# A graph layer on one core: destinations added ahead of the residual, silu ahead of the mean's high part, GpSimd's low part between its two gathers

## The chip, the cores and the metric

The kernel runs on one core of one Trainium2 chip. The time is that of one execution on the device in microseconds (us), the median of several runs. Three runs of the kernel before gave 3488.51 to 3489.52 us, with a median of 3489.03 us.

## What is computed

One layer of a graph network over 50000 nodes of 256 values and 75000 edges (sorted by their source), with a residual and a second normalization. All is float32.

```python
h = concatenate([x[row], x[col]])                      # per edge: source row, destination row
msgs = silu(h @ W1.T + b1) @ W2.T + b2
agg = segment_sum(msgs, row) / (cnt + 1e-08)           # mean over the edges of a node
gi = agg @ w_ih.T + b_ih;  gh = x @ w_hh.T + b_hh      # split in three: r, z, n
r = sigmoid(i_r + h_r);  z = sigmoid(i_z + h_z);  n = tanh(i_n + r * h_n)
x_new = (1 - z) * n + z * x
y = gamma * (x_new - mean) / sqrt(var + 1e-05) + beta
out = layernorm(x + y)
```

## The kernel before

A first stage makes two tables in DRAM: `xa_rows`, x times the source half of W1 (kept as a high and a low part), and `xb_rows`, x times the destination half. It also sorts the edges into a table of slots. Between that and the end runs the stage that the change touches: 391 tiles of 128 nodes. No tile has more than 256 edges here (`rounds <= FAST`, two rounds of 128), so each engine takes the branch that calls `run`.

`run(eng, stages, lo, hi)` writes out one engine's instruction order by hand. At step c it goes through its list of pairs (offset, stage) and issues the stage for tile c + offset. The first steps and the last ones stand alone, and the steps between form a loop of six tiles. An engine takes its list strictly in that order and waits at a semaphore until the tile is there. A product in high precision takes two parts: ACT copies a value to a rounded high part, VectorE subtracts this from the value for the low part, and TensorE multiplies both.

The path of one tile's messages:

- GpSimd: `fetch_slot` (L1260, one tile in three, `sb_slot`) and `gather` (L1268, two indirect DMAs from `xb_rows` into `sb_got`, two tiles ahead).
- TensorE: `spread_sources` (L959, L960), at step c for tile c + 1, spreads the source rows over the edges into a bank.
- VectorE: `add_destinations` (L1107) adds `sb_got` to that bank and writes `sb_pre`. Before the change it stands first in VectorE's list with offset 0.
- ACT: `silu` (L1027 and L1030) makes `sb_msg_h` and `sb_msg` from `sb_pre`, behind `mean_high`, `x_high` and `copy_sel_t` before the change.
- GpSimd: `message_low` (L1281) subtracts the two and writes `sb_msg_l`.
- TensorE: `sum_messages` (L970, L971) sums the messages per node.

The path of the mean behind it, for the tile before: `number` and `inverse` on VectorE (L1161 to L1166), `scale_sum` on ACT (L1066, `sb_mean`), `transpose_mean` on TensorE (L979), `mean_high` on ACT (L1014, `sb_mh`), `mean_low` on VectorE (L1093, `sb_ml`), and `input_gates` on TensorE (L985 to L987 with `split_product`, L930). The gates follow: `gates` on ACT (L1037, `sb_trz`), `reset_gate` and `candidate_input` on VectorE (L1123 `sb_u_sb`, L1130), `candidate` on ACT (L1061), `differ` on GpSimd (L1275, `sb_diff`), `gated_difference` and `new_state` on VectorE (L1136 `sb_zd`, L1142 `sb_xn`), the moments (L1154) and GpSimd's `arguments` and `roots` (L1296, L1301), then `add_beta` (L1184, `sb_xbeta`) and `residual` (L1192, `sb_o_sb`).

TensorE's order in a step is: `transpose_mean` (c-1), `hidden_gates` (c), `input_gates` (c-1), `sum_messages` (c), `spread_sources` (c+1), `hidden_candidate` (c), `transposes` (c+2).

Of the kernel before, what the change touches and what calls it, by code (L numbers as in the profile page):

```python
# [36 lines left out]
NT = -(-N // P)  # L37
# [7 lines left out]
FAST = 2  # L45
# [22 lines left out]
def build(nc, x, src, dst, W1, b1, W2, b2, w_ih, w_hh, b_ih, b_hh, gamma, beta, out):  # L68
    ctx = ExitStack()
    with ctx:  # L70
# [86 lines left out]
        with ExitStack() as tmp:  # L157
            def tb(name, shape, dt):
                return tmp.enter_context(nc.sbuf_tensor("sb_" + name, shape, dt))
# [17 lines left out]
            with nc.Block() as block:  # L177
# [60 lines left out]
                @block.tensor  # L238
                def _(pe):
                    pe.wait_ge(const_made, 2)  # L240
                    for n, (loaded, _, _, blocks) in enumerate(banks_of):
                        pe.wait_ge(loaded, 16)
                        for b, (raw, o, col) in enumerate(blocks):
                            last = nc.tensor.transpose(banks[n][:, b * P:(b + 1) * P], raw[:, o, col:col + P], ident[:, :])
                        last.then_inc(w_transposed, 1)

                @block.scalar
                def _(act):
                    act.wait_ge(rows_ready, 2)
                    nc.scalar.activation(c_high[:, :], c_row[:, :], ACT.Copy).then_inc(rows_high, 1)  # L250
                    for n, (_, target, col, _) in enumerate(banks_of):
                        act.wait_ge(w_transposed, n + 1)
                        if target is None:
                            nc.scalar.activation(flat(wih_t)[:, col:col + 512], banks[n][:, :], ACT.Copy)
                        else:
                            nc.scalar.activation(flat(target[0])[:, col:col + 512], banks[n][:, :], ACT.Copy).then_inc(w_high, 1)
# [57 lines left out]
        with ExitStack() as tmp:  # L314
# [14 lines left out]
            rows = tb("rows", [P, 2, MT, D], F32)  # L329
# [323 lines left out]
        with ExitStack() as tmp:  # L653
# [171 lines left out]
            def run(eng, stages, lo, hi):  # L825
                def step(u, c):
                    for off, stage in stages:
                        if c + off >= 0 and (c >= LO and not isinstance(u, int) or c + off < NT):
                            stage(u, c + off)
                for c in range(lo, LO):  # L830
                    step(0, c)
                with eng.Fori(0, LOOPS) as u:
                    for c in range(LO, LO + XS):
                        step(u, c)
                for c in range(HI, hi):
                    step(0, c)
# [36 lines left out]
            with nc.Block() as block:  # L873
# [135 lines left out]
                def _(act):  # L1009
# [71 lines left out]
                        nc.scalar.activation(m_msg[:, :], m_pre[:, :], ACT.Silu).then_inc(S["m_silu_done"], 1)  # L1081

                    with act.If(rounds["ACT"] <= FAST):
                        run(act, ((-1, mean_high), (1, x_high), (1, copy_sel_t), (0, silu), (-5, second_norm), (2, widen_sel), (0, put_n), (-1, gates), (-1, candidate), (0, scale_sum)), -2, NT + 5)
                    with act.Else():
                        in_turn(act, (widen_sel, put_n, x_high, copy_sel_t, silu, further, scale_sum, mean_high, gates, candidate,
                                      second_norm), further)
# [2 lines left out]
                def _(dve):  # L1090
# [146 lines left out]
                        dve.wait_ge(m_free, q + 1)  # L1237

                    with dve.If(rounds["DVE"] <= FAST):
                        run(dve, ((0, add_destinations), (-1, mean_low), (-5, shift_row), (-4, residual_stats), (-4, residual_stats_there),  # L1240
                                  (-2, gated_difference), (-4, residual_moments), (2, select), (-2, new_state), (1, x_low),
                                  (-2, state_stats), (-2, state_stats_there), (-3, norm_gamma), (-2, state_moments),
                                  (-1, reset_gate), (-1, candidate_input), (0, number), (0, inverse),
                                  (-1, add_beta), (-3, residual)), -2, NT + 5)
                    with dve.Else():
                        in_turn(dve, (select, x_low, add_destinations, further, number, inverse, mean_low, reset_gate,
                                      candidate_input, gated_difference, new_state, state_stats, state_stats_there, apart, state_moments,
# [5 lines left out]
                def _(pool):  # L1253
# [9 lines left out]

                        pool.wait_ge(S["slot_ready"], group_there(u, c))

                    def gather(u, c):
                        for r in range(FAST):
                            pool.indirect_dma_start(got[:, c % 3, r * D:(r + 1) * D], None, xb_rows,  # L1268
                                                    bass.IndirectOffsetOnAxis(ap=slot[:, (c // GROUP) % 2, r, c % GROUP:c % GROUP + 1], axis=0)).then_inc(gathered[c % 3], 16)

                    def differ(u, c):
                        pool.wait_ge(S["cand_done"], XS * u + (c + 1))
                        if c >= 2:
                            pool.wait_ge(S["zd_done"], XS * u + (c - 1))
                        nc.gpsimd.tensor_tensor(diff[:, c % 2, :], xs[:, c % XS, :], cand[:, c % 2, :], ALU.subtract).then_inc(S["diff_done"], 1)  # L1275
# [64 lines left out]
                        nc.gpsimd.tensor_tensor(m_low[:, :], m_msg[:, :], m_high[:, 0:D].bitcast(F32), ALU.subtract).then_inc(S["m_low_done"], 1)  # L1340

                    with pool.If(rounds["POOL"] <= FAST):
                        run(pool, ((2, gather), (0, message_low), (3, slot_there), (-2, arguments), (-4, last_arguments),
                                   (-2, roots), (-4, last_roots), (-1, differ), (4, fetch_slot)), -4, NT + 5)
                    with pool.Else():
                        in_turn(pool, (fetch_slot, slot_there, apart, gather, message_low, further, differ,
                                       state_argument, state_root, residual_argument, residual_root), further)
# [23 lines left out]
```

## Time and profile before

| | |
|---|---|
| median of 3 runs | 3489.03 us |
| profiled execution, its own time | 3490.07 us |
| its span | 3488.1 us |
| TensorE (PE) busy | 3382.0 us, 97% |
| VectorE (DVE) busy | 3181.3 us, 91% |
| ACT busy | 2384.7 us, 68% |
| GpSimd (POOL) busy | 2619.7 us, 75% |
| mean granted TensorE clock | 0.995 |

The span is the time from the first to the last instruction. Busy shares are averages over both stages. Where a row of a timeline has brackets, they give the time that the engine stood idle ahead of this instruction, and what released it. TensorE's matmuls are pipelined, so one starts before the one ahead of it has ended, and the other engines' instructions overlap by some hundredths of a microsecond as well. What an instruction costs in a full queue is the distance between two starts.

### The profile page before, as it was taken

The numbers are of one execution on the slowest core, as the hardware profiler recorded it, in microseconds if no ns is written. First come the engines' busy times: TensorE is split into PE (matmuls) and PEld (weight loads), VectorE is DVE, ScalarE is ACT, GpSimd is POOL, SyncE is SP. The second block draws the span as 40 slices with busy tenths as digits, with TensorE's granted clock in tenths as the row PEclk, the third lists the DMA queues.
The fourth block names the chain that finished last, engine by engine and source line by source line (L and its number), as shares of the span: only waits on it lengthen the run. The fifth ranks groups of instructions, "written<-read, shape, count | busy, mean of one in ns | idle before, by whom it ended". The sixth has DMA issues, their size and how long they took to land.

```text
span 3488.1 us, 90607 instructions
## 1 busy us (share of the span) xinstructions
PE 3382.0 (97%) x22746; PEld 2987.1 (86%) x22747; DVE 3181.3 (91%) x10589; ACT 2384.7 (68%) x5982; POOL 2619.7 (75%) x3189
## 2 busy tenths in 40 slices
PE   6999999999799999999999999999999999999997
PEld 5888888888688888888888888888888888888886
DVE  5888888888599999999999999999999999999998
ACT  4666666666477777777777777777777777777775
POOL 3666666666578777777878777877787878787876
PEclk9999999999899999999999999999999999999999
DMA  5666666666434333333434343433334343434342
GB/s 172 237 236 241 236 240 238 235 235 238 149 119 124 119 122 120 122 122 120 124 120 124 118 124 119 125 119 122 121 119 125 118 125 118 125 118 125 118 124 81
DMA packets 271311, 517.70 MB, mean 148 GB/s; under 512 B 55334, under 2 KB 157766, under 8 KB 258856
## 3 DMA queue, kind: packets, MB, share of 16 engines
q1 hardware_dynamic: 214984, 414.38, 35.8%
q0 software_dynamic: 56288, 102.89, 9.8%
q8 instruction: 14, 0.23, 0.0%
q14 instruction: 25, 0.20, 0.0%
HBM read 311.44 MB, written 205.62 MB: 148 GB/s over the span
## 4 chain that ended last, share of the span: by engine, by line
PE 71%; issue 1%; DVE 1%; ACT 0%; DMA 0%; POOL 0%; SPq 0%; DVEq 0%; ACTq 0%; POOLq 0%
PE bank L930 47%; PE bank L970 5%; PE bank L979 4%; PE bank L960 3%; PE bank L959 3%; PE bank L971 3%; PE bank L985 3%; PE bank L919 2%; PE bank L987 1%; PE bank L921 1%; DVE sb_xn L1142 0%; DMA sb_part<-xa_rows 0%; DVE sb_o_sb L1192 0%; DVE sb_u_sb L1123 0%; POOL sb_rstd L1301 0%
## 5 line engine op out<-in xcount | busy, mean ns | idle before, releaser
L1268 POOL DMA_INDIRECT sb_got<-xb_rows,sb_slot x782 | 793.2, 1014 | 195.6 <-issue 192.6
L630 POOL DMA_INDIRECT edge_table<-sb_pay,sb_index x586 | 576.0, 983 | 196.3 <-issue 189.9
L930 PE MATMUL bank<-sb_whh,sb_xh 128*128 128x512 f32 (+1 forms) x3128 | 708.7, 348 | 0.0
L930 PE MATMUL bank<-sb_wc,sb_mh 128*128 128x512 f32 (+1 forms) x3128 | 681.1, 339 | 0.0
L1281 POOL TENSOR_TENSOR sb_msg_l<-sb_msg,sb_msg_h 128x512 fp32r<-128x512 f32 x391 | 534.5, 1367 | 63.0 <-ACT sb_msg L1030 50.0
L930 PEld LDWEIGHTS bank<-sb_wc,sb_mh 128*128 128x128 f32 x3128 | 508.3, 188 | 74.2
L930 PEld LDWEIGHTS bank<-sb_whh,sb_xh 128*128 128x128 f32 x3128 | 479.3, 190 | 35.9
L1061 ACT ACTIVATE sb_cand<-sb_cand_in 128x256 f32<-128x256 f32 x391 | 163.5, 418 | 382.6 <-DVE sb_cand_in L1130 382.6
L930 PE MATMUL bank<-sb_wc,sb_ml 128*128 128x512 f32 (+1 forms) x1564 | 402.7, 338 | 0.0
L1014 ACT ACTIVATE sb_mh<-bank 128x384 fp32r<-128x384 f32 x391 | 192.7, 493 | 307.1 <-PE bank L979 307.1
L930 PE MATMUL bank<-sb_whh,sb_xl 128*128 128x512 f32 (+1 forms) x1564 | 401.7, 338 | 0.0
L1275 POOL TENSOR_TENSOR sb_diff<-sb_xs,sb_cand 128x256 f32<-128x256 f32 x391 | 287.1, 734 | 133.0 <-ACT sb_cand L1061 132.8
L1192 DVE SCALAR_TENSOR_TENSOR sb_o_sb<-sb_g_sb,sb_rstd,sb_xbeta 128x256 f32<-128x256 f32 x391 | 355.2, 909 | 0.0
L1301 POOL TENSOR_TENSOR sb_rstd<-sb_arg,sb_columns 128x2 f32<-128x2 f32 (+1 forms) x393 | 285.0, 725 | 30.7
L548 DVE CUSTOM_DVE_ANT_0 sb_scratch<-bank,sb_onehot 128x392 f16<-128x392 f32 x586 | 304.5, 556 | 0.0
L930 PEld LDWEIGHTS bank<-sb_wc,sb_ml 128*128 128x128 f32 x1564 | 267.5, 188 | 36.4
L408 PE MATMUL bank<-sb_w1b,sb_xt_high 128*128 128x256 f32 x1564 | 297.6, 312 | 0.0
L494 ACT ACTIVATE sb_rows<-bank 128x256 f32<-128x256 f32 x391 | 150.5, 385 | 212.4 <-PE bank L408 212.4
L930 PEld LDWEIGHTS bank<-sb_whh,sb_xl 128*128 128x128 f32 x1564 | 267.1, 188 | 33.2
L561 DVE TENSOR_TENSOR sb_parts<-bank,sb_parts 128x256 fp32r<-128x256 f32 x391 | 165.9, 424 | 115.6 <-ACT sb_parts L501 106.3
L1107 DVE TENSOR_TENSOR sb_pre<-bank,sb_got 128x512 f32<-128x512 f32 x391 | 265.0, 678 | 3.9 <-PE bank L960 3.9
L970 PE MATMUL bank<-sb_msg_h,sb_sel 128*128 128x258 f32 x782 | 232.5, 319 | 35.1 <-issue 32.4
(149 smaller groups left out, 9524.4 us busy)
## 6 DMA issues: line engine op xcount, KB each, us to landing
sb_part<-xa_rows SPq DMA_DIRECT2D x390, 256.0 KB, 2.8
xa_rows<-sb_parts SPq DMA_DIRECT2D x97, 1024.0 KB
sb_xs<-in_x_dram SPq DMA_DIRECT2D x390, 128.0 KB, 2.0
out_dram<-sb_out_sb SPq DMA_DIRECT2D x390, 128.0 KB, 2.3
sb_x<-in_x_dram SPq DMA_DIRECT2D x97, 512.0 KB
xb_rows<-sb_rows SPq DMA_DIRECT2D x97, 512.0 KB, 2.7
sb_got<-xb_rows,sb_slot POOLq DMA_INDIRECT x782, 3.5
edge_table<-sb_pay,sb_index POOLq DMA_INDIRECT x586
```

Source lines behind the costliest of these rows:

```text
L408: last = nc.tensor.matmul(row_bank[q % 2][:, 0:D], xt[:, q % 2, d, :], w[:, d, :], start=False, stop=(n == 5), skip_group_check=True)
L548: nc.vector.tensor_tensor_reduce(out=scratch[:, half, :], in0=rank_bank[half][:, 0:NW], in1=onehot[:, q, half, :], scale=1.0, scalar=0.0, ...
L630: pool.indirect_dma_start(table, bass.IndirectOffsetOnAxis(ap=index[:, c % 2, n:n + 1], axis=0), pay[:, c % 2, n:n + 1], None, bounds_chec ...
L930: mm = nc.tensor.matmul(bank, left(k), right[:, k, a:z], start=first and n == 0, stop=last and n == 5, skip_group_check=put)
L970: nc.tensor.matmul(b_sum[:, 0:D + 2], sel[:, c % 3, r, :], msg_h[:, c % 2, r, :], start=(r == 0), stop=False)
L1014: nc.scalar.activation(mh[:, c % 2, :], b_mean[:, 0:3 * P], ACT.Copy).then_inc(S["mh_done"], 1)
L1107: nc.vector.tensor_tensor(pre[:, c % 2, :], b_pre[:, :], got[:, c % 3, :], ALU.add).then_inc(S["pre_ready"], 1)
L1192: nc.vector.scalar_tensor_tensor(out=o_sb[:, c % 3, :], in0=g_sb[:, c % 2, :], scalar=rstd[:, c % 3, 0:1], in1=xbeta[:, c % 3, :], op0=ALU ...
L1268: pool.indirect_dma_start(got[:, c % 3, r * D:(r + 1) * D], None, xb_rows, bass.IndirectOffsetOnAxis(ap=slot[:, (c // GROUP) % 2, r, c % G ...
L1275: nc.gpsimd.tensor_tensor(diff[:, c % 2, :], xs[:, c % XS, :], cand[:, c % 2, :], ALU.subtract).then_inc(S["diff_done"], 1)
L1281: nc.gpsimd.tensor_tensor(msg_l[:, c % 2, :, :], msg[:, :, :], msg_h[:, c % 2, :, 0:D].bitcast(F32), ALU.subtract).then_inc(S["msg_l_done" ...
L1301: nc.gpsimd.tensor_tensor(rstd[:, c % 3, k], arg[:, c % 3, k], columns[:, 0:2][:, k], ALU.pow).then_inc(S["rstd_done"], 1)
```

## The change

Three lists of `run` change, and nothing that is computed. VectorE issues `add_destinations` for tile c + 1 at the end of step c, behind `inverse` and ahead of `add_beta` and `residual`, where it had issued it for tile c at the head of step c. ACT issues the two silu instructions for tile c + 1 last in step c, which is right ahead of `mean_high` of step c + 1. GpSimd issues the first of its two gathers, then `message_low`, then the second gather.

```diff
@@ ACT
-run(act, ((-1, mean_high), (1, x_high), (1, copy_sel_t), (0, silu), (-5, second_norm), (2, widen_sel), (0, put_n), (-1, gates), (-1, candidate), (0, scale_sum)), -2, NT + 5)
+run(act, ((-1, mean_high), (1, x_high), (1, copy_sel_t), (-5, second_norm), (2, widen_sel), (0, put_n), (-1, gates), (-1, candidate), (0, scale_sum), (1, silu)), -2, NT + 5)
@@ VectorE
-run(dve, ((0, add_destinations), (-1, mean_low), (-5, shift_row), (-4, residual_stats), (-4, residual_stats_there),
+run(dve, ((-1, mean_low), (-5, shift_row), (-4, residual_stats), (-4, residual_stats_there),
           (-2, gated_difference), (-4, residual_moments), (2, select), (-2, new_state), (1, x_low),
           (-2, state_stats), (-2, state_stats_there), (-3, norm_gamma), (-2, state_moments),
           (-1, reset_gate), (-1, candidate_input), (0, number), (0, inverse),
-          (-1, add_beta), (-3, residual)), -2, NT + 5)
+          (1, add_destinations), (-1, add_beta), (-3, residual)), -2, NT + 5)
@@ GpSimd
-def gather(u, c):
-    for r in range(FAST):
+def gather(u, c, rows=range(FAST)):
+    for r in rows:
         pool.indirect_dma_start(got[:, c % 3, r * D:(r + 1) * D], None, xb_rows, ...)
+def gather_first(u, c):
+    gather(u, c, (0,))
+def gather_second(u, c):
+    gather(u, c, (1,))
-run(pool, ((2, gather), (0, message_low), (3, slot_there), (-2, arguments), (-4, last_arguments),
+run(pool, ((2, gather_first), (0, message_low), (2, gather_second), (3, slot_there), (-2, arguments), (-4, last_arguments),
            (-2, roots), (-4, last_roots), (-1, differ), (4, fetch_slot)), -4, NT + 5)
```

## Rows read from the trace of the kernel before

**Rows 1.** The page's slices: TensorE's busy tenths and the clock granted to it.

```profile
PE   6999999999799999999999999999999999999997
...
PEclk9999999999899999999999999999999999999999
```

**Rows 2.** Waits, 1200 to 3400 us: total us, times, longest us.

```profile
PEld bank L970 <- issue: 58.3, 170, 1.7
...
PE bank L970 <- issue: 28.0, 115, 1.5
```

**Rows 3.** Groups by line, 1200 to 3400 us: busy us, mean ns, idle before.

```profile
L1192 DVE SCALAR_TENSOR_TENSOR sb_o_sb<-sb_g_sb,sb_rstd,sb_xbeta 128x256 f32<-128x256 f32 x339 | 309.5, 913 | 0.0
```

**Rows 4.** Timeline of one tile: start us, duration us, engine, line, operation.

```profile
1990.63 0.68 DVE L1107 TENSOR_TENSOR sb_pre<-bank,sb_got 128x512 f32<-128x512 f32 x1
...
1990.97 0.49 ACT L1014 ACTIVATE sb_mh<-bank 128x384 fp32r<-128x384 f32 x1 [0.91 <-PE bank L979]
...
1991.50 0.42 DVE L1093 TENSOR_TENSOR sb_ml<-bank,sb_mh 128x256 fp32r<-128x256 f32 x1 [0.19 <-ACT sb_mh L1014]
...
1992.17 0.39 PE L985 MATMUL bank<-sb_gi_bias,sb_mh 128*128 128x512 f32 x1
...
1992.41 0.64 ACT L1030 ACTIVATE sb_msg<-sb_pre 128x512 f32<-128x512 f32 x1
1992.41 0.42 DVE L1136 SCALAR_TENSOR_TENSOR sb_zd<-sb_trz,sb_diff 128x256 f32<-128x256 f32 x1
...
1992.93 0.61 ACT L1073 ACTIVATE sb_out_sb<-sb_o_sb,sb_shift,sb_rstd 128x256 f32<-128x256 f32 x1
...
1994.40 0.40 PE L930 MATMUL bank<-sb_wc,sb_ml 128*128 128x256 f32 x2
1994.66 0.17 DVE L1154 BATCH_NORM_AGGREGATE sb_mv<-sb_stats 128x2 f32<-128x6 f32 x1
...
1994.91 0.42 DVE L1123 SCALAR_TENSOR_TENSOR sb_u_sb<-sb_trz,bank 128x256 f32<-128x256 f32 x1
...
1995.62 0.28 PE L960 MATMUL bank<-sb_part,sb_sel_t 128*128 128x256 f32 x1
...
1996.12 0.42 DVE L1184 TENSOR_TENSOR sb_xbeta<-sb_xs,bank 128x256 f32<-128x256 f32 x1
...
1996.31 0.73 POOL L1275 TENSOR_TENSOR sb_diff<-sb_xs,sb_cand 128x256 f32<-128x256 f32 x1 [0.34 <-ACT sb_cand L1061]
...
1997.26 1.00 POOL L1268 DMA_INDIRECT sb_got<-xb_rows,sb_slot  x1 [0.21 <-issue]
```

**Rows 5.** Timeline of a tile in which GpSimd also fetches slots, same columns.

```profile
1983.37 0.73 POOL L1275 TENSOR_TENSOR sb_diff<-sb_xs,sb_cand 128x256 f32<-128x256 f32 x1 [0.35 <-ACT sb_cand L1061]
...
1983.43 0.95 DVE L1192 SCALAR_TENSOR_TENSOR sb_o_sb<-sb_g_sb,sb_rstd,sb_xbeta 128x256 f32<-128x256 f32 x1
...
1984.04 0.39 POOL L1260 COPY sb_slot<-sb_slots 128x12 int32 x1
...
1984.61 1.02 POOL L1268 DMA_INDIRECT sb_got<-xb_rows,sb_slot  x1 [0.17 <-issue]
...
1985.94 1.13 POOL L1268 DMA_INDIRECT sb_got<-xb_rows,sb_slot  x1 [0.31 <-issue]
...
1987.09 1.20 POOL L1281 TENSOR_TENSOR sb_msg_l<-sb_msg,sb_msg_h 128x512 fp32r<-128x512 f32 x1
```

**Rows 6.** Timeline of a tile in which TensorE waits for the mean's low part.

```profile
2504.50 0.42 DVE L1093 TENSOR_TENSOR sb_ml<-bank,sb_mh 128x256 fp32r<-128x256 f32 x1
...
2504.98 0.19 PEld L985 LDWEIGHTS bank<-sb_gi_bias,sb_mh 128*128 128x128 f32 x1 [0.15 <-DVE sb_ml L1093]
2505.10 0.40 PE L985 MATMUL bank<-sb_gi_bias,sb_mh 128*128 128x512 f32 x1
```

**Rows 7.** Timeline, a rare case: VectorE's new state held up.

```profile
2512.54 2.04 DVE L1142 SCALAR_TENSOR_TENSOR sb_xn<-sb_zd,sb_cand 128x256 f32<-128x256 f32 x1
```

**Rows 8.** The page's DMA issues: count and us from issue to landing.

```profile
sb_got<-xb_rows,sb_slot POOLq DMA_INDIRECT x782, 3.5
```

## What the change will do to the time

> **What bounds the kernel now.** I read the slices first, to see which engine is full, then the waits and the groups by line, for the price of a tile and what TensorE waits for, then timelines of single tiles. TensorE is busy nine tenths or more in nearly every slice of the tile stage [rows 1]. The residual L1192 ran 339 times in 2200 us, so a tile takes 2200 / 339.5 = 6.48 us [rows 3]. TensorE's only large waits there stand ahead of L970, which needs the messages' low part: 58.3 us on its weight side and 28.0 us on its matmul side in 340 tiles [rows 2]. They partly count the same time, so at most 86.3 / 340 = 0.25 us of a tile can come back from this wait, and TensorE needs at least 6.23 us for a tile. One tile in three has the larger wait, because GpSimd runs slot fetch, gather, gather, low part in one row, and the low part (1987.09 us, 1.20 us long) then ends latest [rows 5]. The change takes this wait away: silu and low part come about most of a tile earlier. The question is what is late next.
>
> **Which path the change closes.** In the old order the edges' path (spread, add, silu, low part, sum) and the mean's path (sum, scale, transpose, high part, low part, L985) met only in `sum_messages`. In the new order the add of tile c + 1 stands behind `inverse` of tile c, the two silus of tile c + 1 stand ahead of `mean_high` of tile c, and TensorE's L985 of the next step waits for `mean_low` behind that. So every tile goes once round this loop: add, silu, silu, mean high, mean low, input gates, reset gate, candidate input, number, inverse, add. I count from the start of the add, called a.
>
> 1. The add takes 0.68 us [rows 4]. An engine that waits starts 0.04 us after its releaser ends (high part 1990.97 + 0.49 = 1991.46, low part 1991.50) [rows 4].
> 2. Two silus cost 0.52 us each in ACT's queue (1992.41 to 1992.93) [rows 4]. `mean_high` can start at a + 0.68 + 0.04 + 1.04 = a + 1.76.
> 3. High part to low part is 0.53 us (1990.97 to 1991.50) [rows 4]: a + 2.29.
> 4. Where TensorE waited for the low part, L985 came 0.60 us after the low part's start (2504.50 to 2505.10) [rows 6]: a + 2.89.
> 5. L985 to the reset gate is 2.74 us (1992.17 to 1994.91), TensorE's work on the input gates with no wait in it [rows 4]: a + 5.63.
> 6. From the reset gate to the place behind `inverse`, where `add_beta` stood and the add now stands, is 1.21 us (1994.91 to 1996.12) [rows 4]. The add needs the spread too: L960 of that tile ended at 1995.62 + 0.28 = 1995.90, so this is not the later one [rows 4]. The next add starts at a + 6.84.
>
> The loop alone takes 6.84 us against 6.48 us now. What it removes is hidden under it: the wait at L970 is gone (the low part will be there some 2 us early), but TensorE stands still ahead of L985 instead, for about 6.84 - 6.23 = 0.6 us of each tile. Put another way, ACT waited 0.91 us for the transposes ahead of its high part [rows 4]. This looks like room for 1.04 us of silu, but the silus can't use it, since `sb_pre` comes only at a + 0.68.
>
> **VectorE's side of the loop.** From the low part to the end of the moments it is full: 1991.50 to 1994.66 + 0.17 = 3.33 us [rows 4]. That gives a + 5.62 for the reset gate, beside TensorE's a + 5.63. Anything that holds VectorE there lengthens the tile. The residual is the example of what can: it averages 0.913 us, where an operation of its kind and shape, L1136, took 0.42 us [rows 3, 4]. In the timeline it starts 0.06 us after GpSimd's difference and ends 0.28 us after it (1983.37 + 0.73 = 1984.10, 1983.43 + 0.95 = 1984.38) [rows 5]. So an operation of VectorE with two SBUF inputs waits for a GpSimd tensor operation that started first. In the old order the low part lay beside operations of VectorE of which only the new state has two SBUF inputs. Where does it lie now?
>
> - The difference starts 1.40 us after the reset gate (1994.91 to 1996.31) [rows 4], that is at a + 0.19, and ends at a + 0.92. The residual, now behind the add, starts about then and no longer waits. That saves VectorE about 0.5 us in a stretch where it would stand idle until a + 2.29, so it is worth nothing.
> - The first gather starts 0.95 us after the difference (1996.31 to 1997.26) [rows 4] at a + 1.14, lasts 1.00 us, and the low part follows 0.02 us behind it (1985.94 + 1.13 = 1987.07, then 1987.09) [rows 5]: a + 2.16 to a + 3.36. The silus are done by then (a + 1.88).
> - With a slot fetch the gather starts 1.24 us after the difference (1983.37 to 1984.61) and lasts 1.02 us [rows 5]: the low part runs from a + 2.47 to a + 3.67.
> - L1136 stands 0.91 us behind the mean's low part (1991.50 to 1992.41) [rows 4], at a + 3.20, and would end at a + 3.62. Held up, it ends 0.28 us after the low part: a + 3.64, which is nothing, and a + 3.95 with a slot fetch, 0.33 us late in one tile of three. The reset gate goes with it, less the few hundredths by which VectorE's operations overlap: 0.3 us.
>
> The price is 0.3 / 3 = 0.1 us, and the tile takes 6.94 us. The trace has L1136 beside gathers only, so its end of the price from below is nothing, and from above 0.33 us in every tile. I take 0.1 us, since L1136 has the residual's operands and the residual is the nearest row.
>
> The Trainium skill (SBUF — State Buffer, section SBUF: two separate sides) says that VectorE with two SBUF inputs and a GpSimd operation that reads SBUF share an exclusive port pair, and whoever starts first keeps it for its whole instruction. The residual's 0.28 us behind the difference agrees. By that rule L1136 waits as above and the sum is the forecast; by the trace's L1136 alone, which was never held, it is the second rival.
>
> **What costs nothing.** The second gather moves behind the low part, to about a + 3.5 or a + 3.9. It lands 3.5 us after its issue [rows 8], and its tile is added two steps later, so more than 5 us are left. `arguments` behind it wait for the moments at a + 5.6, later than the gather's end. SP's queue is not passed; its loads of the next source rows are released by the spread as before.
>
> **Sum.** 6.94 - 6.48 = 0.46 us for each of 391 tiles is 180 us. The profiled execution took 3490.07 us (span 3488.1 us), 1.0 us over the median of the three runs, which is nothing here. 3490 + 180 = 3670 us.
>
> **The rivals.**
>
> - *Faster, the other side.* The mean's path has slack, the silus fit into ACT's idle 0.91 us, and the wait at L970 simply goes: at best 0.25 us a tile, 3490 - 99 = 3391 us. For it speaks ACT's idle time. Against it: it needs the next round of the loop below 6.48 us, so 0.36 us have to come out of steps 1 to 6, and even an add that waits for nothing but the spread gains 1996.12 - 1995.94 = 0.18 us. It decides from `mean_high` earlier than a + 1.40. Chance 0.04.
> - *No port conflict.* The tile takes 6.84 us: 0.36 x 391 = 141 us, 3631 us. Chance 0.20.
> - *An earlier add.* VectorE reaches it as soon as the spread lets it, the 0.18 us above: 6.66 us, 3560 us. Against it: number and inverse stand ahead. Chance 0.08.
> - *VectorE held in every tile.* L1136 waits 0.33 us each time, or a gather holds the new state as in the rare case of 2.04 us where 0.42 is usual [rows 7]: 7.17 us, 0.69 x 391 = 270 us, 3760 us. Chance 0.12.
> - *The clock falls.* TensorE's busy share goes to 6.23 / 6.94 = 90%. A tile at 1.2 GHz instead of 2.4 GHz takes at least 12.5 us, so one tile in twenty would add 110 us: 3780 us. Against it: in the first slice TensorE was busy only six tenths, and the clock was nine tenths or more [rows 1]. Chance 0.03.
> - *It doesn't do what it says.* The lists changed are not those that run, or the waits order the work as before: 3490 us. Against it, the timelines show exactly the order of the old lists [rows 4, 5]. Chance 0.03.
>
> **How the numbers follow.** The forecast has 0.50, as 3640 to 3700 us. The range of 3570 to 3735 us holds it, the case without a conflict, and most of the way to the cases of 3560 and 3760 us, whose prices are ends and not middles. Faster by over 0.2% has 0.04, within 0.2% (about what a measurement of this kernel can tell from no change) 0.03, slower 0.93.
>
> **What the profile of the changed kernel would show.** Right: TensorE's wait moves from L970 to L985, released by the mean's low part, about 0.6 us a tile; the silus stand directly ahead of the high part, the first 0.04 us behind the add's end, and ACT's wait ahead of L1014 is gone; the residual falls to about 0.42 us; L1136 grows in one tile of three; 391 tiles of 6.8 to 7.0 us. Wrong: a wait that stays at L970, an L985 without a wait, or an add that stands well behind `inverse` because something else holds it (the spread, or the gather).

## The result, and the profile after

The changed kernel takes 3645.19 us, the median of three runs (3644.88 to 3645.58), against 3489.03 us before: a ratio of 1.0448, with a 95% interval of 1.0424 to 1.0471, or 156 us more. The forecast was 3670 us in a range of 3570 to 3735 us. The profiled span is 3642.8 us, and the mean granted clock is 0.995 as before, so the rival with a falling clock is out.

First, the chain of work that ended last, as shares of the span: by engine in the profile before, then by engine and by line in the profile after.

```profile
PE 71%; issue 1%; DVE 1%; ACT 0%; DMA 0%; POOL 0%; SPq 0%; DVEq 0%; ACTq 0%; POOLq 0%
...
DVE 40%; issue 26%; ACT 6%; DVEq 1%; ACTq 1%; PE 1%; DMA 0%; POOL 0%; SPq 0%; POOLq 0%
DVE sb_pre L1107 7%; ACT sb_mh L1014 5%; DVE sb_stats L1147 4%; DVE sb_u_sb L1123 4%; DVE sb_stats L1197 4%; DVE sb_xn L1142 4%; DVE sb_g_sb L1177 3%; DVE sb_sel L1115 3%; DVE sb_shift L1216 2%; DVE sb_mv L1204 2%; DVE sb_mean L1161 2%; DVE sb_mv L1154 1%; DVE sb_inv L1162 1%; DVE sb_zd L1136 1%; DVE sb_xl L1099 1%
```

TensorE had 71% of it and is nearly gone (1%). ("Issue" is time in which the engine waited for nothing that the profile shows.) The work that ends last now runs through VectorE, the add at its head, and ACT's high part.

Then the waits, 1200 to 3400 us of the kernel after, which answer to [rows 2]:

```profile
DVE sb_ml L1093 <- ACT sb_mh L1014: 279.4, 320, 0.9
...
PEld bank L985 <- DVE sb_ml L1093: 207.4, 320, 0.7
...
PE bank L985 <- DVE sb_ml L1093: 60.7, 267, 0.3
ACT sb_msg_h L1027 <- DVE sb_pre L1107: 57.8, 319, 0.2
```

No wait at L970 is left among the longest. Ahead of L985 TensorE's weight side waits 207.4 / 320 = 0.65 us in every tile, for the mean's low part. Part of that lies under matmuls that still run: the matmul side waits only 60.7 / 320 = 0.19 us there. VectorE in turn waits for the high part, and ACT's silu for the add.

And the groups by line in the same stretch, which answer to [rows 3] (busy us, mean ns, idle before):

```profile
L1287 POOL TENSOR_TENSOR sb_msg_l<-sb_msg,sb_msg_h 128x512 fp32r<-128x512 f32 x320 | 382.9, 1197 | 8.8
...
L1136 DVE SCALAR_TENSOR_TENSOR sb_zd<-sb_trz,sb_diff 128x256 f32<-128x256 f32 x320 | 197.0, 616 | 15.6
...
L1192 DVE SCALAR_TENSOR_TENSOR sb_o_sb<-sb_g_sb,sb_rstd,sb_xbeta 128x256 f32<-128x256 f32 x319 | 152.4, 478 | 0.0
...
L1260 POOL COPY sb_slot<-sb_slots 128x12 int32 x106 | 20.7, 195 | 0.0
```

320 tiles in 2200 us are 6.88 us a tile. The residual fell from 913 to 478 ns, and L1136 now takes 616 ns as its mean over all tiles, where it took 425 ns before.

Last, one turn of the loop in the timeline after (start us, duration us, engine, line, operation), which answers to [rows 4]:

```profile
2003.89 0.69 DVE L1107 TENSOR_TENSOR sb_pre<-bank,sb_got 128x512 f32<-128x512 f32 x1
...
2004.61 0.64 ACT L1027 ACTIVATE sb_msg_h<-sb_pre 128x512 fp32r<-128x512 f32 x1 [0.22 <-DVE sb_pre L1107]
...
2005.67 0.47 ACT L1014 ACTIVATE sb_mh<-bank 128x384 fp32r<-128x384 f32 x1
...
2006.17 0.42 DVE L1093 TENSOR_TENSOR sb_ml<-bank,sb_mh 128x256 fp32r<-128x256 f32 x1 [0.88 <-ACT sb_mh L1014]
2006.23 1.21 POOL L1287 TENSOR_TENSOR sb_msg_l<-sb_msg,sb_msg_h 128x512 fp32r<-128x512 f32 x1
...
2006.52 0.20 DVE L1216 TENSOR_SCALAR sb_shift<-sb_mv,sb_rstd 128x1 f32<-128x1 f32 x1
...
2006.65 0.50 PE L985 MATMUL bank<-sb_gi_bias,sb_mh 128*128 128x512 f32 x1 [0.27 <-DVE sb_ml L1093]
...
2007.09 0.64 DVE L1136 SCALAR_TENSOR_TENSOR sb_zd<-sb_trz,sb_diff 128x256 f32<-128x256 f32 x1
...
2009.65 0.39 DVE L1123 SCALAR_TENSOR_TENSOR sb_u_sb<-sb_trz,bank 128x256 f32<-128x256 f32 x1
...
2010.77 0.69 DVE L1107 TENSOR_TENSOR sb_pre<-bank,sb_got 128x512 f32<-128x512 f32 x1
```

The add starts at a = 2003.89. The silu starts at a + 0.72, the high part at a + 1.78, the low part at a + 2.28, L985 at a + 2.76, the reset gate at a + 5.76 and the next add at a + 6.88. L1136 ends at 2007.73, which is 0.29 us behind GpSimd's low part (2006.23 + 1.21 = 2007.44).

This tile has a slot fetch. In the tile before it, without one, L1136 is held just the same:

```profile
1996.96 0.69 DVE L1107 TENSOR_TENSOR sb_pre<-bank,sb_got 128x512 f32<-128x512 f32 x1
...
1998.11 1.16 POOL L1268 DMA_INDIRECT sb_got<-xb_rows,sb_slot  x1 [0.16 <-issue]
...
1999.30 1.20 POOL L1287 TENSOR_TENSOR sb_msg_l<-sb_msg,sb_msg_h 128x512 fp32r<-128x512 f32 x1
...
2000.16 0.62 DVE L1136 SCALAR_TENSOR_TENSOR sb_zd<-sb_trz,sb_diff 128x256 f32<-128x256 f32 x1
```

### The profile page after: what moved, and what is told of

The parts are those of the page before. It is cut to its first block, busy times and chain, and to the rows that moved or that the text cites. A ratio compares the mean times of both kernels' runs of the same rounds, so it can differ in the third digit from the quotient of the medians.

```text
span 3642.8 us, 90544 instructions
## 1 busy us (share of the span) xinstructions
PE 3482.7 (96%) x22746; PEld 2950.1 (81%) x22747; DVE 3052.9 (84%) x10589; ACT 2461.6 (68%) x5982; POOL 2549.3 (70%) x3189
## 4 chain that ended last, share of the span: by engine, by line
DVE 40%; issue 26%; ACT 6%; DVEq 1%; ACTq 1%; PE 1%; DMA 0%; POOL 0%; SPq 0%; POOLq 0%
DVE sb_pre L1107 7%; ACT sb_mh L1014 5%; DVE sb_stats L1147 4%; DVE sb_u_sb L1123 4%; DVE sb_stats L1197 4%; DVE sb_xn L1142 4%; DVE sb_g_sb L1177 3%; DVE sb_sel L1115 3%; DVE sb_shift L1216 2%; DVE sb_mv L1204 2%; DVE sb_mean L1161 2%; DVE sb_mv L1154 1%; DVE sb_inv L1162 1%; DVE sb_zd L1136 1%; DVE sb_xl L1099 1%
## 5 line engine op out<-in xcount | busy, mean ns | idle before, releaser
L1268 POOL DMA_INDIRECT sb_got<-xb_rows,sb_slot x782 | 817.9, 1046 | 134.7 <-issue 131.3
L1287 POOL TENSOR_TENSOR sb_msg_l<-sb_msg,sb_msg_h 128x512 fp32r<-128x512 f32 x391 | 467.9, 1197 | 18.6 <-ACT sb_msg L1030 7.9
L1093 DVE TENSOR_TENSOR sb_ml<-bank,sb_mh 128x256 fp32r<-128x256 f32 x391 | 166.0, 425 | 342.5 <-ACT sb_mh L1014 342.5
L1302 POOL TENSOR_TENSOR sb_arg<-sb_mv,sb_columns 128x2 f32<-128x2 f32 (+1 forms) x393 | 75.5, 192 | 516.7 <-DVE sb_mv L1154 513.2
L1049 ACT ACTIVATE sb_sel<-sb_sel 128x256 fp32r<-128x256 f16 x391 | 163.4, 418 | 299.2 <-DVE sb_sel L1115 299.2
L1027 ACT ACTIVATE sb_msg_h<-sb_pre 128x512 fp32r<-128x512 f32 x391 | 247.9, 634 | 74.1 <-DVE sb_pre L1107 74.1
L985 PEld LDWEIGHTS bank<-sb_gi_bias,sb_mh 128*128 128x128 f32 x391 | 72.7, 186 | 253.7 <-DVE sb_ml L1093 253.7
```

The source lines that it names most:

```text
L1027: nc.scalar.activation(msg_h[:, c % 2, :, 0:D], rows_of_pre, ACT.Silu)
L1093: nc.vector.tensor_tensor(ml[:, c % 2, :], b_mean[:, 0:2 * P], mh[:, c % 2, 0:2 * P], ALU.subtract).then_inc(S["ml_done"], 1)
L1287: nc.gpsimd.tensor_tensor(msg_l[:, c % 2, :, :], msg[:, :, :], msg_h[:, c % 2, :, 0:D].bitcast(F32), ALU.subtract).then_inc(S["msg_l_done" ...
```

## The experiments

Eleven kernels ran. Each has a ratio to runs of the kernel before on the same chip, with its 95% interval. `...` in a cut of code stands for what the edit leaves alone. Tile times are 2200 us divided by the tiles counted between 1200 and 3400 us. The differences are against the changed kernel, unless another is named.

### The parts of the change, one by one

**e1_act_old**, without ACT's part:

```diff
-run(act, (..., (-1, candidate), (0, scale_sum), (1, silu)), -2, NT + 5)
+run(act, ((-1, mean_high), (1, x_high), (1, copy_sel_t), (0, silu), (-5, second_norm), ...), -2, NT + 5)
```

> VectorE's and GpSimd's lists as changed, ACT's list as before (silu of tile c behind the copy of the transposed selection). Theory (the loop through the silus ahead of the mean's high part costs the time, the two other parts don't): the loop add, silu, mean, gates is open again, no wait of TensorE at L985 beyond 0.05 us a tile; the low part starts behind the silu, some 2.7 us into the tile in every tile, also where slots are fetched, so the wait at L970 is that of the tiles without a fetch: a tile of 6.34 us, 3490 - 0.14 x 391 = 3435 us. Rival (the late add itself costs, because it delays VectorE's end of the step): stays above 3600 us.

Measured: 3445.55 us, ratio 0.9872 (0.9855 to 0.9888), 345 tiles or 6.38 us. The whole loss comes with ACT's place of the silus: 200 us lie between this kernel and the changed one. It is 10 us slower than the theory said. The other two parts together are a gain, though no larger than that of GpSimd's part alone (next run).

**e5_pool_only**, GpSimd's part alone, on the kernel before:

```diff
-run(pool, ((2, gather), (0, message_low), (3, slot_there), ...
+run(pool, ((2, gather_first), (0, message_low), (2, gather_second), (3, slot_there), ...
```

> Only GpSimd's list is changed (low part between the two gathers), VectorE and ACT as before. Theory (the old kernel lost its time at L970 because both gathers and the slot fetch stood ahead of the low part): the low part starts as soon as the silu is done, about 2.7 us into the tile, in every tile; 6.34 us a tile, 3435 us. Rival (the low part so early meets VectorE's new state L1142, which is then held until 0.28 us behind it, every tile): VectorE 0.8 us late, 3490 us or more.

Measured: 3442.31 us, ratio 0.9866 (0.9849 to 0.9882). The wait at L970 fell to 11.2 + 1.1 us, from 58.3 + 28.0 us [rows 2]. The new state did not get held. It starts together with the low part, and GpSimd's low part waits for it instead (1465 ns as its mean, against 1197 ns in the changed kernel):

```profile
2005.63 1.48 POOL L1287 TENSOR_TENSOR sb_msg_l<-sb_msg,sb_msg_h 128x512 fp32r<-128x512 f32 x1 [0.64 <-ACT sb_msg L1030]
2005.63 0.42 DVE L1142 SCALAR_TENSOR_TENSOR sb_xn<-sb_zd,sb_cand 128x256 f32<-128x256 f32 x1
```

**e2_dve_only**, VectorE's part alone, on the kernel before:

```diff
-run(dve, ((0, add_destinations), (-1, mean_low), ...
+run(dve, ((-1, mean_low), ...
-          (-1, add_beta), (-3, residual)), -2, NT + 5)
+          (1, add_destinations), (-1, add_beta), (-3, residual)), -2, NT + 5)
```

> Only VectorE's list is changed (the add ahead of the residual), ACT and GpSimd as before. Theory: the add is early and nobody uses it; the residual is no longer held by GpSimd's difference (0.48 instead of 0.91 us) and that is worth nothing; the wait at L970 stays, one large one in three tiles: 3485 to 3495 us. Rival (VectorE's time counts by its sum, so 0.4 us less of it shortens a tile by 0.1 us or more): under 3450 us.

Measured: 3459.29 us, ratio 0.9912 (0.9895 to 0.9928). Both expectations missed: it is faster by 30 us, and not by way of VectorE's sum. Its timeline in a tile with a slot fetch:

```profile
2010.62 0.73 POOL L1281 TENSOR_TENSOR sb_diff<-sb_xs,sb_cand 128x256 f32<-128x256 f32 x1 [0.34 <-ACT sb_cand L1061]
...
2011.30 0.19 POOL L1260 COPY sb_slot<-sb_slots 128x12 int32 x1
...
2011.36 0.47 DVE L1192 SCALAR_TENSOR_TENSOR sb_o_sb<-sb_g_sb,sb_rstd,sb_xbeta 128x256 f32<-128x256 f32 x1
```

In [rows 5] the residual waited behind the difference, and the slot copy behind it took 0.39 us and ended at 1984.43, just after the residual. Here the residual comes later, and the copy takes 0.19 us. The hold goes both ways: what VectorE gets first, GpSimd waits for. The copy's 0.2 us stood in GpSimd's row ahead of the low part, in just the tiles where L970 waited longest, and that wait fell from 58.3 + 28.0 to 20.9 + 5.2 us. Between 1200 and 1600 us of the kernel before, 19 of 20 slot copies are followed, 4.3 us later, by a wait of about 0.4 us at L970; here none of these is left. No run changes the copy's time alone, so that the 30 us are its doing is argued from the traces.

### Is it the loop?

**e6_add_old**, VectorE's list as before, ACT's and GpSimd's as changed:

```diff
-run(dve, ((-1, mean_low), ...
+run(dve, ((0, add_destinations), (-1, mean_low), ...
-          (1, add_destinations), (-1, add_beta), (-3, residual)), -2, NT + 5)
+          (-1, add_beta), (-3, residual)), -2, NT + 5)
```

> ACT's and GpSimd's lists as changed, VectorE's as before: the add for tile c + 1 stands behind the residual instead of behind the inverse. Theory (one loop runs through add, silus, mean's high part, gates and inverse): the loop gets the add of beta and the residual, which is held by the difference, on top: 0.34 + 0.9 us, and loses L1136's hold of 0.1 us, a tile of 7.9 to 8.0 us, 3645 + 1.1 x 391 = 4075 us. Rival (it is the silus' place in ACT's list alone that costs, by its 1.04 us ahead of the high part; VectorE's place of the add doesn't matter): 3645 us.

Measured: 4053.01 us, ratio 1.1616 (1.1597 to 1.1635), 277 tiles or 7.94 us. Putting the add of beta and the residual into the loop adds 1.06 us to each tile. With the silus where the change has them, the place of the add counts nearly as summed: the theory had 1.24 us for the two operations, less 0.1 us of L1136's hold, which is gone here (425 ns).

**e4_zd_early**, VectorE's stretch shortened:

```diff
-run(dve, ((-1, mean_low), (-5, shift_row), (-4, residual_stats), (-4, residual_stats_there),
-          (-2, gated_difference), (-4, residual_moments), (2, select), (-2, new_state), (1, x_low),
+run(dve, ((-2, gated_difference), (-1, mean_low), (-5, shift_row), (-4, residual_stats), (-4, residual_stats_there),
+          (2, select), (-4, residual_moments), (-2, new_state), (1, x_low),
```

> The changed kernel with the gated difference L1136 issued ahead of the mean's low part, where VectorE stands idle for some 0.9 us, and the selection ahead of the residual's moments. Theory (VectorE's stretch from the mean's low part to the reset gate, with L1136's hold of 0.2 us in it, sets the tile of 6.89 us): the stretch loses 0.45 us of L1136's place and 0.2 us of its hold, TensorE's stretch from L985 to the reset gate (0.48 + 2.74 us) takes over, a tile of 6.61 us, 3645 - 0.28 x 391 = 3535 us. Rival 1 (TensorE sets it already, the hold lies beside it): 3645 us. Rival 2 (only the hold counts, ACT's order takes over behind it): 3645 - 0.2 x 391 = 3567 us.

Measured: 3603.48 us, ratio 1.0326 (1.0309 to 1.0343), 324 tiles or 6.79 us. It gains 42 us and not 110. VectorE did set the tile, but only 0.1 us ahead of TensorE. My sum for TensorE's stretch had an error: it put 0.48 us to L985, as the turn above shows, beside 2.74 us from L985 on, as [rows 4] has it for an L985 without a wait. Where TensorE has waited, L985 comes earlier and the products behind it later, and only the sum of steps 4 and 5 of the prediction (0.60 + 2.74 us) holds. The turn of e11_both_ahead below shows it: 3.33 us.

**e7_split_silu**, on e4_zd_early:

```diff
-run(act, ((-1, mean_high), (1, x_high), ..., (0, scale_sum), (1, silu)), -2, NT + 5)
+run(act, ((-1, mean_high), (0, silu_full), (1, x_high), ..., (0, scale_sum), (1, silu_high)), -2, NT + 5)
```

> The kernel of e4_zd_early with its second silu (the one for the full value) issued behind the mean's high part instead of ahead of it; the same instructions in number and size. Theory (the loop runs through both silus): it loses one silu of 0.53 us, 6.78 - 0.53 = 6.25 us, which is about what TensorE needs by itself, so a tile of 6.3 to 6.35 us and 3430 to 3450 us. Rival (the silus' place is not the cause but ACT's total or the later selection, spreading and gates): 3603 us as e4_zd_early.

Measured: 3505.89 us, ratio 1.0045 (1.0028 to 1.0061), 337 tiles or 6.53 us. Half of the silus' work moved out of the loop takes 98 us away, more than the rival allows, but over 60 us less than the theory had. The halves of the selection (L1115, here L1118) averaged 543 ns against 229 in the changed kernel, so the selection was now held too. The pair e8 and e9 below tests that.

### Which operations does GpSimd hold?

**e3_pool_old**, without GpSimd's part:

```diff
-run(pool, ((2, gather_first), (0, message_low), (2, gather_second), ...
+run(pool, ((2, gather), (0, message_low), ...
```

> VectorE's and ACT's lists as changed, GpSimd's as before (both gathers ahead of the low part). a is the start of the add. Theory (VectorE's operations with two SBUF inputs wait out a low part that started first, so the place of the low part decides): the low part starts behind the second gather, at a + 3.6 us (a + 3.9 with a slot fetch), lasts 1.2 us and no longer meets L1136 (0.42 us again instead of 0.62) but starts ahead of the new state L1142 (due at a + 3.9 us), which is held until a + 5.1 us: 0.7 us late in two tiles of three, more in the third, a tile of about 7.4 us, 3645 + 0.5 x 391 = 3840 us. Rival (GpSimd's order doesn't matter once the low part has time): L1136's hold goes and nothing comes for it, 6.78 us, 3600 us.

Measured: 4121.75 us, ratio 1.181 (1.179 to 1.183), 271 tiles or 8.12 us. The theory had the right side, but less than half of the size (195 of 477 us over the changed kernel), and it named the wrong operation. The timeline of one tile of e3_pool_old:

```profile
2000.11 0.42 DVE L1093 TENSOR_TENSOR sb_ml<-bank,sb_mh 128x256 fp32r<-128x256 f32 x1 [0.88 <-ACT sb_mh L1014]
2000.44 0.95 POOL L1268 DMA_INDIRECT sb_got<-xb_rows,sb_slot  x1 [0.30 <-issue]
2001.03 1.89 DVE L1136 SCALAR_TENSOR_TENSOR sb_zd<-sb_trz,sb_diff 128x256 f32<-128x256 f32 x1
2001.42 1.20 POOL L1287 TENSOR_TENSOR sb_msg_l<-sb_msg,sb_msg_h 128x512 fp32r<-128x512 f32 x1
```

L1136 starts 0.59 us into a gather and 0.39 us ahead of the low part, and still it ends only at 2002.92, 0.30 us behind the low part's end at 2002.62. So it waited out a low part that started after it. This looks like the rare case of [rows 7], 2.04 us, but here nearly every tile has it (1835 ns as the mean of 271). That the gather held it first, and GpSimd went on into the low part without letting VectorE in, is my reading and is not shown: a gather alone did not hold the L1136 of [rows 4], which started 0.50 us into one. Nor does a gather with the low part right behind it always hold, as a tile of e10_split2 (below) shows:

```profile
2000.35 1.18 POOL L1271 DMA_INDIRECT sb_got<-xb_rows,sb_slot  x1 [0.16 <-issue]
...
2001.32 0.41 DVE L1145 SCALAR_TENSOR_TENSOR sb_xn<-sb_zd,sb_cand 128x256 f32<-128x256 f32 x1
2001.55 1.24 POOL L1290 TENSOR_TENSOR sb_msg_l<-sb_msg,sb_msg_h 128x512 fp32r<-128x512 f32 x1
```

The new state starts 0.97 us into the gather and 0.23 us ahead of the low part, and takes its usual time. What decides between the two cases stays open.

**e8_silu_behind**, a try for a faster kernel (VectorE's early add and GpSimd's split kept):

```diff
+run(act, ((-1, mean_high), (0, silu), (1, x_high), (1, copy_sel_t), (0, put_n), (-5, second_norm), (2, widen_sel), (-1, gates), (-1, candidate), (0, scale_sum)), -2, NT + 5)
+run(dve, ((-1, mean_low), (-2, gated_difference), (-5, shift_row), (-2, new_state), (2, select), (-4, residual_stats),
+          (-4, residual_stats_there), (1, x_low), (-4, residual_moments), (-2, state_stats), ...
```

> A try for a kernel that beats both: VectorE's early add and GpSimd's split gathers as changed, both silus right behind the mean's high part, ACT's put_n ahead of the second norm, and VectorE's gated difference and new state moved ahead of the selection and the residual's statistics, so that they are over when the low part starts. Theory (in e1_act_old and e5_pool_only TensorE still loses 0.07 to 0.15 us a tile ahead of L970, because the low part is held 0.28 us by the new state): low part from 2.3 to 3.5 us into the tile instead of 2.7 to 4.2, a tile of 6.2 to 6.27 us, 3400 to 3420 us. Rival (6.33 us is TensorE's own time or that of the mean's path): 3440 us.

Measured: 3782.79 us, ratio 1.0837 (1.0819 to 1.0855). Missed widely. A stretch of its timeline:

```profile
2002.65 0.42 DVE L1142 SCALAR_TENSOR_TENSOR sb_xn<-sb_zd,sb_cand 128x256 f32<-128x256 f32 x1
2002.94 1.20 POOL L1287 TENSOR_TENSOR sb_msg_l<-sb_msg,sb_msg_h 128x512 fp32r<-128x512 f32 x1 [0.52 <-ACT sb_msg L1030]
2002.98 1.36 DVE L1115 TENSOR_SCALAR sb_sel<-sb_lane,sb_slot 128x128 f16<-128x128 f16 x2
```

The selection, an f16 comparison with one tensor as its input and one column of `sb_slot` beside it, starts 0.04 us behind the low part and ends 0.20 us behind its end. So it is held too, for 1 us in each tile (the halves average 727 ns here and 249 ns in the next run).

**e9_silu_behind2**, on e8_silu_behind, moves the selection alone:

```diff
-run(dve, ((-1, mean_low), (-2, gated_difference), (-5, shift_row), (-2, new_state), (2, select), ...
+run(dve, ((2, select), (-1, mean_low), (-2, gated_difference), (-5, shift_row), (-2, new_state), ...
```

> e8_silu_behind with the selection L1115 moved to the head of VectorE's list, ahead of the mean's low part, where VectorE stood idle, so that neither the selection nor an operation with two SBUF inputs falls on GpSimd's low part. Theory (GpSimd's low part holds the selection, too, though it has one tensor input: in e8 its two halves took 1.34 us instead of 0.38 us, ending 0.19 us behind the low part, and that 1.0 us was e8's loss): the selection takes 0.4 us again, the tile falls from 7.26 us to 6.25 to 6.35 us, 3410 to 3445 us. Rival (e8 lost by its order as such, the late state or ACT's order): over 3650 us.

Measured: 3422.96 us, ratio 0.9816 (0.9802 to 0.9829), 6.31 us a tile, as expected. That is 360 us for the place of one pair of small instructions. This kernel beats the one before by 1.8%.

### The loop with no port conflict in it

**e10_split2**, one silu ahead of the high part and one behind it, with VectorE's order such that nothing is held by the low part:

```diff
+run(act, ((-1, mean_high), (0, silu_full), (1, x_high), (1, copy_sel_t), (-5, second_norm), (0, put_n), (-1, gates), (2, widen_sel), (-1, candidate), (0, scale_sum), (1, silu_high)), -2, NT + 5)
+run(dve, ((-2, gated_difference), (-1, mean_low), (-2, new_state), (-5, shift_row), (-4, residual_stats),
+          (-4, residual_stats_there), (1, x_low), (-4, residual_moments), (-2, state_stats), (-2, state_stats_there), (-3, norm_gamma), (-2, state_moments), (2, select), ...
```

> The changed kernel with its second silu behind the mean's high part, as in e7_split_silu, and VectorE's order such that nothing it holds or is held by falls on GpSimd's low part: gated difference, mean's low part, new state, and the selection last ahead of the reset gate; ACT widens the selection behind the gates. Theory (in e7 the selection was held 0.6 us by the low part, which kept VectorE's stretch at 3.6 us and the tile at 6.54 us; the loop itself is now add 0.72 + silu 0.53 + high part 0.50 + TensorE's 3.33 + 1.15 us = 6.23 us): 6.3 to 6.35 us a tile, 3430 to 3450 us. Rival (one silu in the loop still costs beside what e7 showed): 3500 us or more.

Measured: 3422.81 us, ratio 0.9815 (0.98 to 0.983), 348 tiles or 6.32 us. The tile is as expected, the time 7 us below the range.

**e11_both_ahead**, the same with both silus ahead, on e10_split2:

```diff
-run(act, ((-1, mean_high), (0, silu_full), (1, x_high), ..., (0, scale_sum), (1, silu_high)), -2, NT + 5)
+run(act, ((-1, mean_high), (1, x_high), ..., (0, scale_sum), (1, silu_high), (1, silu_full)), -2, NT + 5)
-run(dve, ((-2, gated_difference), (-1, mean_low), (-2, new_state), ...
+run(dve, ((-2, gated_difference), (-2, new_state), (-1, mean_low), ...
```

> e10_split2 with both silus ahead of the mean's high part, as the change has them, and the new state issued ahead of the mean's low part, so that again nothing of VectorE's falls on GpSimd's low part. Theory (silus ahead of the high part cost by their 0.53 us each in the loop, and e10's mean path of 6.32 us hides none of the second one beyond 0.08 us): add 0.72 + silus 1.05 + high part 0.52 + TensorE's 3.33 + 1.15 us = 6.77 us, 3423 + 0.45 x 391 = 3600 us, the same as e4_zd_early. Rival (the changed kernel was slow by its port conflicts alone, and with them gone it is as fast as the others): 3423 to 3450 us.

Measured: 3604.77 us, ratio 1.0314 (1.0295 to 1.0332), 324 tiles or 6.79 us. As expected by the theory. In its groups by line, neither the new state, the gated difference nor the selection is held:

```profile
L1145 DVE SCALAR_TENSOR_TENSOR sb_xn<-sb_zd,sb_cand 128x256 f32<-128x256 f32 x324 | 137.9, 426 | 11.1
L1139 DVE SCALAR_TENSOR_TENSOR sb_zd<-sb_trz,sb_diff 128x256 f32<-128x256 f32 x324 | 136.0, 420 | 0.0
L1118 DVE TENSOR_SCALAR sb_sel<-sb_lane,sb_slot 128x128 f16<-128x128 f16 x648 | 125.0, 236 | 0.0
```

One turn of its loop, with the lines of the add, the mean's low part, the reset gate and the next add:

```profile
2009.02 0.69 DVE L1110 TENSOR_TENSOR sb_pre<-bank,sb_got 128x512 f32<-128x512 f32 x1
...
2011.31 0.42 DVE L1096 TENSOR_TENSOR sb_ml<-bank,sb_mh 128x256 fp32r<-128x256 f32 x1
...
2014.64 0.42 DVE L1126 SCALAR_TENSOR_TENSOR sb_u_sb<-sb_trz,bank 128x256 f32<-128x256 f32 x1 [0.52 <-PE bank L930]
...
2015.79 0.69 DVE L1110 TENSOR_TENSOR sb_pre<-bank,sb_got 128x512 f32<-128x512 f32 x1
```

The reset gate here waits 0.52 us for TensorE, where in the changed kernel it waited for nothing but VectorE's own queue. So the loop by itself costs a tile of 6.79 us. One silu out of it (with the new state's place going along) is worth 182 us by the medians (174 us by the two ratios), or 0.47 us a tile. e11_both_ahead and e4_zd_early give about the same 3604 us by different orders of VectorE.

## Why the prediction was right, and where it was off

- **The bound moves from L970 to L985.** Shown by the waits after. The 0.65 us a tile on the weight side are near the 0.6 us of the prediction, but that was TensorE's whole loss in a tile, and the matmul side waited only 0.19 us there; so the place is confirmed and the size only roughly. That ACT's idle time can't be used by the silus is shown by e1, e10 and e11.
- **Steps 1 to 6, the loop.** Predicted 6.84 us without a conflict; e11_both_ahead and e4_zd_early measured 6.79 us. The add and its release took 0.72 us, as said. The two silus took 1.06 us (1.04 said) and high to low part 0.50 us (0.53 said). The largest miss is step 6, reset gate to add: 1.12 us in the first turn shown above and 1.15 us in that of e11_both_ahead, against 1.21 us, which came from a single tile.
- **VectorE's side, the price of the port.** The mechanism was right, its place and size were off. The step that failed is the forecast that L1136 is held by 0.33 us in one tile of three and by nothing in the others. It is held in all tiles, by 616 - 425 = 0.19 us on average. The cause lies in the low part's start, which came at a + 2.34 us in both turns above. Without a slot fetch a + 2.16 us was said, but the gather ahead of it took 1.16 us and not the 1.00 us of [rows 4]; why, no run settles. With a slot fetch a + 2.47 us was said, but the slot copy took only 0.19 us, for the reason that e2 shows. From the mean's low part to the reset gate this made 3.48 us, where TensorE alone needs 3.33 us (e11). In the tile it is 6.88 - 6.79 = 0.09 us, near the 0.1 us that the sum had. That this term came out right is luck: a hold said too long, in too few tiles, gave about the same.
- **The sum.** 6.94 - 6.48 = 0.46 us was said and 6.88 - 6.48 = 0.40 us came, which times 391 is 156 us, the measured difference. The 0.06 us too much are nearly all in the steps of the loop.
- **"The residual no longer waits, worth nothing."** True in the changed kernel. On its own VectorE's part is worth 30 us (e2), by way of GpSimd's slot copy, which the prediction did not look at.
- **The rivals.** Faster: refuted. An earlier add: refuted, it still stands behind `inverse`, 6.88 us after the last one. No port conflict: 3631 us said, and 3604 us measured where the conflict was taken away. VectorE held in every tile: L1136 is, by 0.2 us instead of 0.33 us; the new state is not (412 ns as its mean).

## What to carry to other kernels

When an instruction moves in an in-order queue, follow the ring that its new neighbours close, across all engines, and add it up: idle time of an engine is of use only if the moved work can start in it. A change made of three parts may hold two good ones; here each of those alone was 30 to 47 us faster, and the third, on top of both, cost 200. And on VectorE and GpSimd, read durations against the neighbour's: an operation that takes a multiple of its usual time, and ends 0.2 to 0.3 us behind one of the other engine, is waiting. Moved to a place where VectorE stood idle, the selection gave back 360 us (e9).

## What the runs showed of the hardware that I had not expected

- An operation of VectorE that starts during a GpSimd gather can be held to the end of the tensor operation right behind the gather, though it started ahead of that one: 1.89 us for L1136 in e3_pool_old, where 0.42 us is usual. The prediction took it that the operation that starts first goes first; this row speaks against that, if its start is the start of its work. The L1136 of [rows 4] and the new state of e10_split2 were not held, and what decides is open.
- The hold isn't limited to two SBUF inputs: the f16 selection took 1.36 us beside the low part. The Trainium skill (SBUF — State Buffer, section Who interferes with whom) counts `tensor_scalar` among the operations that can run in a mode that takes both ports, and so contend with GpSimd. The run agrees, with 0.41 us at a free place (e9) and 1.36 us beside the low part (e8). Not every `tensor_scalar` is held: L1216, of one f32 column, took 0.20 us within the low part in the first turn of the kernel after.
- GpSimd waits as well: 0.39 us for a slot copy behind a waiting residual [rows 5], 0.19 us without one. The low part took 1.48 us beside a new state that started with it (e5), and about 1.2 us otherwise.

What sets the 6.32 us of e9_silu_behind2 and e10_split2 was not taken apart.
